# Decoder layer: the context's projections stand between the key and the query phase instead of ahead of and behind the first chunk

**Profiler page.** How to read it: one execution, slowest core, us unless ns; L and a number is a source line. 1 busy time by engine, 2 the same in 40 slices (tenths; PEclk the granted TensorE clock), 3 DMA queues, 4 the chain that set the end, 5 groups by cost and what they waited for, 6 DMA issues and landing times.

```text
span 726.5 us, 16412 instructions
## 1 busy us (share of the span) xinstructions
PE 669.6 (92%) x5918; PEld 527.0 (73%) x5919; DVE 420.3 (58%) x1084; ACT 295.2 (41%) x625; POOL 245.2 (34%) x261
## 2 busy tenths in 40 slices
PE   4899999986799999997979999999999999999994
PEld 2688888872457677775666555788888888888884
DVE  3555555424567667784422875454455655654898
ACT  1144444445456555541232411224345555555321
POOL 3011233100104422344123007777425665665000
PEclk9999999997799999998989999999999999999997
DMA  7952111100001011110011007822225554553952
GB/s 259 327 238 92 58 48 48 48 4 1 1 0 58 14 49 59 59 59 28 31 59 58 1 0 245 307 103 102 89 67 160 160 160 151 166 162 109 403 190 102
DMA packets 43855, 77.61 MB, mean 107 GB/s; under 512 B 7648, under 2 KB 32032, under 8 KB 42784
## 3 DMA queue, kind: packets, MB, share of 16 engines
q1 hardware_dynamic: 35920, 57.69, 23.0%
q0 software_dynamic: 6912, 18.95, 7.3%
q10 hardware_dynamic: 976, 0.33, 0.2%
HBM read 34.86 MB, written 33.70 MB: 94 GB/s over the span
## 4 chain that ended last, share of the span: by engine, by line
PE 84%; DVE 7%; POOL 2%; issue 2%; ACT 2%; DMA 1%; DVEq 0%; SPq 0%; POOLq 0%; ACTq 0%
PE pO L754 26%; PE pK L754 22%; PE pF L754 19%; PE pT L754 10%; PE pT L1197 3%; PE pT L942 2%; POOL ARENA L488 2%; DVE X L1690 2%; PE pT L774 1%; ACT ARENA L590 1%; DMA ARENA<-in_xwvT 1%; DVE ln_st L1248 1%; DVE ARENA L1365 1%; DVE ARENA L1362 1%; DVE ARENA L1371 1%
## 5 line engine op out<-in xcount | busy, mean ns | idle before, releaser
L521 POOL DMA_INDIRECT rows_y<-XN,DEST x80 | 80.7, 1009 | 71.2 <-DVE DEST L1666 65.0
L437 POOL TENSOR_SCALAR ln_ve<-ln_mv 128x4 f32<-128x4 f32 x24 | 5.6, 231 | 258.1 <-DVE ln_mv L1252 257.0
L754 PE MATMUL pK<-XN 128*128 128x128 f32 x640 | 85.2, 276 | 1.5 <-DVE XN L1652 1.5
L515 POOL DMA_INDIRECT slots_x<-XN,SLOT x64 | 64.5, 1007 | 63.5 <-DVE SLOT L1593 44.3
L754 PE MATMUL pO<-SPLIT 128*128 128x256 f32 (+2 forms) x456 | 74.4, 311 | 5.6 <-DVE SPLIT L1497 3.9
L754 PEld LDWEIGHTS pK<-XN 128*128 128x128 f32 x640 | 77.8, 192 | 2.1 <-DVE XN L1652 1.7
L754 PE MATMUL pT<-SPLIT 128*128 128x256 f32 (+1 forms) x480 | 75.6, 311 | 0.0
L754 PEld LDWEIGHTS pT<-SPLIT 128*128 128x128 f32 x480 | 66.1, 194 | 11.0 <-issue 6.1
L754 PEld LDWEIGHTS pO<-SPLIT 128*128 128x128 f32 (+1 forms) x456 | 64.7, 192 | 12.7 <-DVE SPLIT L1497 4.5
L658 ACT ACTIVATE WQO<-pK 128x512 f32<-128x512 f32 (+1 forms) x48 | 28.4, 595 | 62.4 <-PE pK L754 62.3
L754 PE MATMUL pO<-ARENA,XN 128*128 x160 | 47.9, 381 | 0.3 <-DVE XN L1657 0.3
(11 more groups left out here) (222 smaller groups left out, 1385.3 us busy)
## 6 DMA issues: line engine op xcount, KB each, us to landing
slots_x<-ARENA SPq DMA_DIRECT2D x12, 860.0 KB, 5.7
XN<-slots_x SPq DMA_DIRECT2D x80, 129.0 KB, 2.1
X<-in_x SPq DMA_DIRECT2D x8, 512.0 KB, 5.7
XN<-ARENA SPq DMA_DIRECT2D x8, 512.0 KB, 3.3
XT<-ARENA SPq DMA_DIRECT2D x8, 512.0 KB, 3.1
ARENA<-in_wgu SPq DMA_DIRECT2D x2, 2048.0 KB, 16.4
XN<-rows_y SPq DMA_DIRECT2D x4, 1024.0 KB, 8.3
ARENA<-rows_y SPq DMA_DIRECT2D x4, 1024.0 KB, 16.8
```

Of the source, the lines that this page charges most:

```text
L515: pool.indirect_dma_start(slots_x, bass.IndirectOffsetOnAxis(ap=SLOT[:, j, t:t + 1], axis=0), XN3T[:, t, :], None).then_inc(sc, 16)
L521: pool.indirect_dma_start(rows_y, bass.IndirectOffsetOnAxis(ap=DEST[:, s % 8:s % 8 + 1], axis=0), YE[:, s % 4, :], None).then_inc(ye_out[s ...
L754: return pe.matmul(out_, lhsT, rhs, start=start, stop=stop, **kw)
```

**Old kernel.**

| what | value |
|---|---|
| profiled execution, its own time | 728.25 us |
| its span in the profile | 726.5 us |
| TensorE busy (matmul) | 669.6 us, 92% |
| chain that ended last: TensorE's share | 84% |
| mean granted TensorE clock of the core | 0.973 |
| granted clock, 160 to 170 us, 170 to 180 us, 180 to 200 us | 1.00, 0.62, 0.76 |
| TensorE busy, 160 to 170 us, 170 to 180 us | 8.62 us, 3.94 us |
| chunk 1's first feature products, from their start to the exponential behind them | 173.88 to 177.73 us |
| chunk 2's second feature products, from their start to the end on the chain | 200.39 to 202.39 us |

**Computes.**

```python
# x: (4, 1024, 256), ctx: (4, 77, 256), all float32
x = x + linear_attention(layernorm(x), Wq, bq, Wk, bk, Wv, bv, Wo, bo, orf)  # 16 heads, 64 random features
# cross attention on the context
n = layernorm(x)
queries = n @ Wq.T + bq
keys = ctx @ Wk.T + bk
values = ctx @ Wv.T + bv
attn = softmax(einsum('bqc,bkc->bqk', queries, keys) / 16)
x = x + (n + einsum('bqk,bkc->bqc', attn, values)) @ Wo.T + bo
# feed-forward: one shared expert and the best 2 of 16 experts for each token
x = x + moe(layernorm(x))
```

**Modification.** The five context products move behind the key phase: keys and values behind the first chunk's quotient in the query phase, keys times query weights behind the first feature products of chunk 1, the rest at the end of chunk 1's turn. Their banks and the engines that evict them change with that (`KT` and `GQ` by ScalarE, the others by VectorE, with a semaphore for each). The temporaries move from the arena into the space of the shared expert's weights, so these weights are loaded after the last context product. At the front the first chunk, the three attention weights (a semaphore each) and the second chunk are loaded first; the context and its weights come behind all chunks. VectorE splits the key weight ahead of the first normalization. `VP` is evicted by two instructions instead of four.

```diff
@@ -152,9 +152,11 @@
         KDT = ARENA[:, 0:4096].rearrange("p (b q n) -> p b q n", b=2, q=4)
         QPHI = ARENA[:, 4096:8192].rearrange("p (i n) -> p i n", i=8)
         QSQ = ARENA[:, 0:KD * CT].rearrange("p (k n) -> p k n", k=KD)
-        XBQ = ARENA[:, 2048:2048 + KD * P].rearrange("p (k n) -> p k n", k=KD)
-        KT, VT = (ARENA[:, 2304 + KD * B * SKV * i:2304 + KD * B * SKV * (i + 1)].rearrange("p (h n) -> p h n", h=KD) for i in range(2))
-        XWQ, XWK, XWV = (ARENA[:, 6656 + 512 * i:7168 + 512 * i].rearrange("p (h n) -> p h n", h=KD) for i in range(3))
+        sg, su = (a[:, :, :].rearrange("p k n -> p (k n)") for a in (SG, SU))
+        XWK, XWQ = (sg[:, 512 * i:512 * i + 512].rearrange("p (h n) -> p h n", h=KD) for i in range(2))
+        XBQ = sg[:, 1024:1280].rearrange("p (k n) -> p k n", k=KD)
+        KT, VT = (su[:, KD * B * SKV * i:KD * B * SKV * (i + 1)].rearrange("p (h n) -> p h n", h=KD) for i in range(2))
+        XWV = SD[:, 0:KD, :]
         KVT = ARENA[:, 7168:8192].rearrange("p (b s m) -> p b s m", b=B, s=4)
         WQH = SPLIT[:, 6144:6656].rearrange("p (k n) -> p k n", k=KD)
         WQL = SPLIT[:, q0:q0 + KD * D].rearrange("p (k n) -> p k n", k=KD)
...
@@ -337,33 +341,28 @@
         def _(sp):
             n = [0] * 4
             sp.dma_start(X[:, 0:TPC, :], tok(x, 0)).then_inc(ld_x[0], 16)
-            for dst, src in ((CTXT, feat(ctxT)), (XWK, feat(xwkT)), (XWV, feat(xwvT))):
-                sp.dma_start(dst, src).then_inc(ld_ctx, 16)
-            for dst, src in ((WK, wkT), (WV, wvT), (WQ, wqT)):
-                sp.dma_start(dst, feat(src)).then_inc(ld_kv, 16)
-            with nc.allow_non_contiguous_dma(reason="a few hundred bias values"):
-                for i, b in enumerate((xbk, xbv, xbq)):
-                    sp.dma_start(XB[:, (i + 1) % 3, :], b.rearrange("(k p) -> p k", p=P)).then_inc(ld_xb, 16)
+            for n, (dst, src) in enumerate(((WK, wkT), (WV, wvT), (WQ, wqT))):
+                sp.dma_start(dst, feat(src)).then_inc(ld_w[n], 16)
             sp.dma_start(X[:, TPC:2 * TPC, :], tok(x, 1)).then_inc(ld_x[1], 16)
-            for dst, src in ((XWQ, feat(xwq)), (XWO, feat(xwoT))):
-                sp.dma_start(dst, src).then_inc(ld_xqo, 16)
-            sp.dma_start(XBOR[:, :], xbo[None, :].to_broadcast((P, D))).then_inc(ld_prep, 16)
             sp.wait_ge(cleared, 1)
             sp.dma_start(RP[:, 1, :], normpair_d).then_inc(ld_prep, 16)
             for i in range(4):
                 for a in range(2):
                     sp.dma_start(RP[32 * i + DK * a:32 * i + DK * a + DK, 0, M * a:M * a + M], orfT).then_inc(orf_in, 16)
             for c in range(2, CH):
-                sp.dma_start(X[:, TPC * c:TPC * c + TPC, :], tok(x, c)).then_inc(ld_x[2], 16)
+                sp.dma_start(X[:, TPC * c:TPC * c + TPC, :], tok(x, c)).then_inc(ld_x[2 if c < 4 else 3], 16)
...
+            for dst, src in ((CTXT, feat(ctxT)), (XWK, feat(xwkT)), (XWV, feat(xwvT))):
+                sp.dma_start(dst, src).then_inc(ld_ctx, 16)
+            for dst, src in ((XWQ, feat(xwq)), (XWO, feat(xwoT)), (XBOR[:, :], xbo[None, :].to_broadcast((P, D)))):
+                sp.dma_start(dst, src).then_inc(ld_xqo, 16)
             sp.dma_start(WO, feat(woT)).then_inc(ld_attn, 16)
             for dst, src in ((BOR[:, :], bo[None, :].to_broadcast((P, D))), (TRI[:, :], tri_d),
                              (DESC[:, :], desc16_d.to_broadcast((P, E))), (IOTA[:, :], iota_d.to_broadcast((P, ST))),
                              (YROW[:, :], yrow_d)):
                 sp.dma_start(dst, src).then_inc(ld_late, 16)
-            for dst, src in ((SG, feat(sgT)[:, :, 0:SW]), (SU, feat(suT)[:, :, 0:SW]), (GW, feat(gwT)),
-                             (SGU[:, :, 0:SF[-1]], feat(sgT)[:, :, SW:SFF]), (SGU[:, :, SF[-1]:P], feat(suT)[:, :, SW:SFF]),
-                             (SD[:, 0:NF - 1, :], feat(sdT[0:(NF - 1) * P, :])), (SD[0:SF[-1], NF - 1, :], sdT[(NF - 1) * P:SFF, :])):
-                sp.dma_start(dst, src).then_inc(ld_ffn, 16)
 
...
@@ -376,6 +375,11 @@
             with sp.Fori(0, CH) as c:
                 sp.wait_ge(t1_ps, 2 * c + 2)
                 zero(c + NZ - CH)
+            sp.wait_ge(ctx_ps, VP_PS + B)
+            for dst, src in ((GW, feat(gwT)), (SG, feat(sgT)[:, :, 0:SW]), (SU, feat(suT)[:, :, 0:SW]),
+                             (SGU[:, :, 0:SF[-1]], feat(sgT)[:, :, SW:SFF]), (SGU[:, :, SF[-1]:P], feat(suT)[:, :, SW:SFF]),
+                             (SD[:, 0:NF - 1, :], feat(sdT[0:(NF - 1) * P, :])), (SD[0:SF[-1], NF - 1, :], sdT[(NF - 1) * P:SFF, :])):
+                sp.dma_start(dst, src).then_inc(ld_ffn, 16)
             with sp.Fori(0, CH) as d:
                 sp.wait_ge(ln[2][4], TPC * (d + 1))
                 sp.dma_start(XN3T[:, bass.ds(TPC * d, TPC), 0:D], XN3C).then_inc(xn3_save, 16)
...
@@ -491,8 +495,6 @@
             pool.wait_ge(v_ps, 2 * CH)
             pool.wait_ge(kv_ev, 4)
             attn_state(0)
-            ctx_products(0)
-            ctx_values(0)
             for c in range(1, CH + 3):
                 if c >= 3:
                     third_norm(c - 3)
@@ -501,6 +503,12 @@
                 b = c // 2
                 if c % 2 and b + 1 < B:
                     attn_state(b + 1)
+                if c == 1:
+                    pool.wait_ge(ctx_v, GK_V + KD)
+                    pool.wait_ge(ctx_a, GQ_A + 1)
+                    ctx_products(0)
+                    pool.wait_ge(ctx_v, VP_V + KD)
+                    ctx_values(0)
                 if c % 2 and 1 <= b < B:
                     ctx_products(b)
                 if c % 2 == 0 and 2 <= b <= B:
...
@@ -565,8 +573,8 @@
             act.preload_act_table_set("natural_log_exp_and_others")
             act.wait_ge(cleared, 2)
             act.activation(SIG[:, 0:1], HALF[:, 0:1], ACT.Exp).then_inc(warm, 1)
-            act.wait_ge(ld_kv, 16 * 3)
-            for w_h, w in ((WKVH[:, 0], WK), (WKVH[:, 1], WV), (WQH, WQ)):
+            for n, (w_h, w) in enumerate(((WKVH[:, 0], WK), (WKVH[:, 1], WV), (WQH, WQ))):
+                act.wait_ge(ld_w[n], 16)
                 act.copy(r32(w_h), w).then_inc(wkv_hi, 1)
             act.wait_ge(ld_first, 16 * NFIRST)
             body1(0, None, 0)
...
@@ -634,6 +642,14 @@
                     act.copy(r32(WOH), WO).then_inc(wo_hi, 1)
                 inverse(c, 0)
                 inverse(c, 1)
+                if c == 0:
+                    act.wait_ge(ld_xb, 16 * 3)
+                    for m in range(KD):
+                        act.wait_ge(ctx_ps, KT_PS + m + 1)
+                        act.activation(KT[:, m, :], pK[m][:, 0:B * SKV], ACT.Identity, bias=XB[:, 1, m:m + 1]).then_inc(ctx_a, 1)
+                if c == 1:
+                    act.wait_ge(ctx_ps, GQ_PS + 1)
+                    act.copy(GQ[:, :], pK[0][:, 0:B * SKV]).then_inc(ctx_a, 1)
                 if f >= 0:
                     copy_x3(f)
                 if e >= 0:
...
@@ -783,6 +799,7 @@
 
             def k_proj(c):
                 pe.wait_ge(x1_lo, 2 * c + 2)
+                pe.wait_ge(wkv_lo, 3)
...
@@ -848,33 +865,8 @@
                     kv(d, 0, 1 - par)
 
 
-            pe.wait_ge(ld_ctx, 16 * 3)
-            W2 = B * SKV
-            ctx_t = [CTXT[:, 0, :], CTXT[:, 1, :]]
-            for m in range(KD):
-                project(pF[m], XWK, ctx_t, m).then_inc(prep_ps, 1)
-            for m in range(KD):
-                project(pO[m], XWV, ctx_t, m).then_inc(prep_ps, 1)
             pe.wait_ge(ld_first, 16 * NFIRST)
-            pe.wait_ge(wkv_lo, 3)
-            pe.wait_ge(prep_ev, 4)
             body1(0, None, None, 0)
-
-            pe.wait_ge(ld_xqo, 16 * 2)
-            pe.wait_ge(prep_ev, 2)
-            pe.wait_ge(xbq_rdy, 1)
-            pe.wait_ge(v_ev, 2)
-            for m in range(KD):
-                project(pT[m], XWQ, [KT[:, 0, :], KT[:, 1, :]], m).then_inc(prep_ps, 1)
-            for k in range(KD):
-                last = mm(pK[0][:, 0:W2], XBQ[:, k, :], KT[:, k, :], start=(k == 0), stop=(k == KD - 1))
-            last.then_inc(prep_ps, 1)
-            for b in range(B):
-                dst = (pF[b // 2])[0:SKV, D * (b % 2):D * (b % 2) + D]
-                for k in range(KD):
-                    last = mm(dst, VT[:, k, b * SKV:b * SKV + SKV], XWO[:, k, :], start=(k == 0), stop=(k == KD - 1))
-                last.then_inc(prep_ps, 1)
-            pe.wait_ge(prep_ev, 11)
             pe.wait_ge(ld_prep, 16 * NPREP)
             pe.wait_ge(r_ready, 1)
             body1(1, 0, None, 1)
...
@@ -903,12 +895,55 @@
                                           KVX[:, b, w, HW * p:HW * p + HW], EPS[:, 0:1], tile_position=(0, 32 * r))
                 last.then_inc(nb_ps, 1)
 
+            W2 = B * SKV
+            ctx_t = [CTXT[:, 0, :], CTXT[:, 1, :]]
+
+            def ctx_keys():
+
+                pe.wait_ge(ld_ctx, 16 * 3)
+                for m in range(KD):
+                    project(pK[m], XWK, ctx_t, m).then_inc(ctx_ps, 1)
+
```

(140 more changed lines are left out.)

**After the run.** Faster: a run takes 2.3% less time than it did.

The changed kernel took 710.21 us (median of 4 runs, 709.67 to 711.5) against 726.3 us for the kernel before on the same chip (725.75 to 728.11): a ratio of 0.9769, 95% interval 0.9751 to 0.9787. The forecast was 711 us. The span of the profiled execution fell from 726.5 to 709.7 us, and TensorE's busy share rose from 92% to 94%.

What follows compares the result with a forecast made beforehand. The prediction took TensorE to set the pace where the change acts, though it twice stands idle or is held up. It summed 725.9 - 12.4 + 1 - 3 = 711.5 us, predicting 711 us, range 707 to 715.5 us.

Steps and rivals of the forecast that it cites:

- The start of chunk 0: Start of the kernel: the last bias load holds chunk 0 until about 10.6 us, key projection at about 13.8 us.
- The slow start: Chunk 0 in the key phase: TensorE's slow first products now fall on it and cost about 1.9 us.
- The moved products: Between the phases: context products of 4.6, 2.3 and about 4.5 us meet idle gaps or waits; about 1 us sticks out.
- The query products: Query phase: keys times query weights, 2.3 us, meet the wait for the exponentials of chunk 1.
- the last block: End of chunk 1's turn: bias and output products, about 4.5 us, meet an idle gap of 3.97 us.
- The clock: After the filled first gap: TensorE near full clock; two feature stages and output projection about 4 us shorter, 3 counted.
- The loads of the shared expert's weights: Later stages: feed-forward weights, now loaded later, have some 15 us before chunk 3 wants them; little changes.
- its largest term: Start and key phase: chunk 1 starts near 25.5 us instead of 37.9, 12.4 us gained.
- The way to a slower kernel: Between the phases: all 11.4 us of products on the path at half clock, 22.8 us, giving 736 us; chance slower 0.02.

Runs made afterwards that it cites:

- the first alone: The kernel before, with products nobody reads in the idle gap before chunk 1's first feature products only: 726.01 us against 727.68, ratio 0.9975.

**Why the prediction was right in the total, and where it was not in its terms.**

**The main cause.** The kernel went from 726.3 to 710.2 us. Two causes make this up. The larger: the context's products and the waits around them left the key phase, where TensorE is the bound; the first feature products of the query phase, those of chunk 1, came 12.15 us earlier (161.73 us instead of 173.88). When the keys and values alone were put back between chunks 0 and 1, the kernel took 0.9864 of the time of the kernel before and not 0.9769, 6.9 us more, and chunk 1 started 4.6 us later than in the trace of the changed kernel whose chunk 0 ran alike. The other three products were not put back alone. The smaller: the products now stand where TensorE used to be idle, and the clock no longer falls; from chunk 1's first feature products to chunk 3's it took 37.27 us instead of 42.14, 4.87 us less. When the kernel before was given products nobody reads at the same three places, with nothing else changed, that stretch took 37.26 us, the granted clock stayed at 1.00, and the kernel took 723.74 us against 727.76, with 11.4 us more to compute. The changed kernel took 710.14 us beside it: the 13.6 us between the two are those of the start and the key phase.

**The start of chunk 0: right.** The prediction said that the last bias load would hold the transposes until 10.6 us and that the first key product would follow at 13.8 us. It was 10.61 and 13.98 us. That the load order matters was not priced: with the context's loads ahead again chunk 1 started 2.59 us later.

**The slow start: seen, but its size is not fixed.** The prediction gave 1.9 us for chunk 0 running at the slow rate. From the first key product to the start of the last value eviction it took 25.35 - 13.98 = 11.37 us, against 29.13 - 20.46 = 8.67 us before: 2.70 us. In a second trace of the changed kernel it took 24.34 - 14.15 = 10.19 us: 1.52 us. The old kernel spent its slow start on context products; the new one spends it on the transposes and the first products of chunk 0. With unread products ahead of chunk 0 the way from its transposes to chunk 1's took 12.31 us instead of 15.67 and 14.48 us in these two traces. So the gain at chunk 1 was 11.65 us in the first and 12.67 us in the second, where 12.4 was forecast. In the first the key phase and the stage behind it brought half a microsecond more, 12.15 us. That the forecast fits so well is in part luck: the trace behind it could not tell when the rate would rise.

**The moved products: right.** Keys and values, 4.6 us, were to fit a gap of 4.59 us. They did: TensorE was ready again at 161.5 us, and VectorE finished the quotient that the features wait for at 161.63 us. The query products fell into the wait for the exponentials, whose end set the next features as before. Of the last block 0.64 us stuck out (from the quotient products of chunk 1 to the features of chunk 2 it took 8.26 us instead of 7.62), where 1 us was forecast.

**The clock: right in kind, too small.** The prediction saw that a filled gap would keep the clock up, put about 4 us on chunk 1's two feature stages and the output projection, and counted 3. Its own numbers give 2 x 1.85 = 3.7 us for the two stages alone, which left 0.3 us for the projection; measured, that went from 4.19 to 3.14 us. That stretch, from the first features to the quotient products of chunk 1, went from 187.69 - 173.88 = 13.81 us to 170.93 - 161.73 = 9.20 us: 4.61 us. It also missed that the clock fell a second time before, in chunk 2's first features behind the second gap (2.9 us from 195.31 us on, against 2.0 us now). The pair of 0.70 us at 195.31 us, which it took as the sign of full clock, is the start of these features: it stood behind an empty gap of 3.97 us, and the pair at 196.24 us took 1.11 us. From the start of chunk 2's features to chunk 3's 0.90 us more was gained (20.71 us to 19.81 us). So the middle brought 4.61 - 0.64 + 0.90 = 4.87 us, where the prediction had 3 - 1 = 2. This is the term that was mis-sized. The granted clock shows the same: before it was 0.62 between 170 and 180 us, with TensorE busy for 3.94 us, and in the changed kernel 1.00 from 160 to 180 us, with 9.8 and 10.0 us busy of each 10. The Trainium skill, "TensorE: Matmul & The Clock Gate", Part 1, "What's actually happening", says that the default state is the throttled one and that activity releases it; these rows agree.

**The loads of the shared expert's weights: right.** They run between 180 and 190 us (DMA share 0.70), are over by 190 us, and chunk 3 begins at 199.00 us.

**The total.** The prediction summed a gain of 14.4 us: 12.4 us up to the query phase and 2 us net behind it. The traces show 12.15 and 4.87 us, less 0.2 us lost behind chunk 3; the medians differ by 16.1 us. The time fell within the range since its largest term, the key phase, was nearly right. That it lies only 0.8 us from the forecast is in part luck: the sum of 711.5 us was given as 711, and it started from 725.9 us where the median with one more execution is 726.3. The gain itself was 1.7 us larger than forecast.

**The way to a slower kernel** had all 11.4 us of products on the path at half clock. Measured, 0.64 us lay on the path, at full clock, and as many products added to the kernel before made it 4.0 us faster.

**What to carry to other kernels.**

Work that a TensorE-bound phase doesn't need belongs where TensorE waits for a chain of other engines; there it is nearly free (0.64 us here), and where the wait brings the clock down it pays for itself: 11.4 us of useless products made this kernel 4.0 us faster. Fill every wait of such a stretch, as the first alone brought 2.25 of 4.87 us. And in these kernels whatever came first on TensorE paid the slow rate, so when the first work is moved away, expect its successor to inherit that cost (1.5 and 2.7 us in two traces).

**What the runs showed of the hardware.**

- The granted clock of a stretch can read 1.00 while the products take twice their time. In the changed kernel it reads 1.00 from 10 to 20 us, where six products take 2.93 us that take 1.53 us at 20.91 us. The slow start is seen in the durations alone. The Trainium skill, "TensorE: Matmul & The Clock Gate", "Seeing it yourself", says that the recorded clock events have been observed to be unreliable and should not be fully trusted one by one; the rows here agree.
- The slow start does not end at the same point in every execution. The same twelve products took 4.37 us in one execution of the changed kernel and 3.19 us in another, which alone moves chunk 1 by 1.2 us. The Trainium skill, "TensorE: Matmul & The Clock Gate", Part 1, "What's actually happening", says that the number of slow products varies from run to run of the same kernel; the two traces agree.
- The clock can fall behind a wait of 2.17 us, and some time after the wait is over. With the first gap filled, the products behind that wait began at full rate and fell to half rate 0.5 us later (a pair of 1.02 us at 177.74 us, granted clock 0.89 from 170 to 180 us); with products in that wait too, there was no fall. Behind a wait of 3.97 us the kernel before began at full rate as well (0.70 us at 195.31 us) and fell at 196.24 us.
